# Score masks added by sixteen 32x32 tile products a round instead of four full-array ones

**Profiler page.** The page is one execution under the profiler, slowest core; times in us unless marked ns, Lnnn a source line. Parts: engine busy times, 40 slices in busy tenths (PEclk is TensorE's granted clock), DMA queues, the critical chain, the costliest instruction groups (busy, mean ns, idle before and its releaser), DMA issues.

```text
span 599.6 us, 13543 instructions
## 1 busy us (share of the span) xinstructions
PE 546.7 (91%) x5741; PEld 414.2 (69%) x5742; DVE 352.2 (59%) x670; ACT 278.1 (46%) x498; POOL 114.5 (19%) x125
## 2 busy tenths in 40 slices
PE   4899988999999999999998989999998989999845
PEld 2576655889777656988766658887776568987513
DVE  4877546566564655575654565574654455562697
ACT  0255444523446346342545536342474657336532
POOL 4342100012322100021512000041312001333100
PEclk9999999999999999999999999999999999999979
DMA  9800120010510100100500200203100100000001
GB/s 328 372 2 1 37 71 2 11 62 1 210 39 2 59 14 2 71 1 1 212 1 37 73 1 1 71 1 131 83 1 3 71 1 1 1 0 2 3 1 38
DMA packets 4675, 30.27 MB, mean 50 GB/s; under 512 B 1153, under 2 KB 1665, under 8 KB 2818
## 3 DMA queue, kind: packets, MB, share of 16 engines
q1 hardware_dynamic: 4610, 29.35, 13.0%
HBM read 28.82 MB, written 0.52 MB: 49 GB/s over the span
## 4 chain that ended last, share of the span: by engine, by line
PE 69%; DVE 16%; ACT 10%; issue 3%; POOL 2%; DVEq 0%; POOLq 0%
PE psD L344 15%; PE QD L643 12%; PE psD L656 9%; PE QD L434 6%; DVE AQ L1812 5%; PE QD L472 4%; ACT PTR L1269 3%; PE psD L338 3%; PE QD L420 3%; PE psD L382 2%; ACT hs L1235 2%; PE psD L492 2%; PE psD L513 2%; PE psD L499 2%; DVE MX L1809 2%
## 5 line engine op out<-in xcount | busy, mean ns | idle before, releaser
L1269 ACT ACTIVATE PTR<-QD 128x2048 f32<-128x2048 f32 x40 | 75.1, 1878 | 46.3 <-PE QD L472 30.4
L643 PE MATMUL QD<-HH,WFH 128*128 128x256 f32 x224 | 68.7, 307 | 1.6 <-DVE WFL L1916 1.3
L1812 DVE TENSOR_REDUCE AQ<-QD 128x8 f32<-128x2048 f32 (+1 forms) x24 | 55.0, 2290 | 23.1 <-PE QD L434 22.9
L2519 POOL TENSOR_TENSOR rstd<-ms,mhalf 128x2 f32<-128x2 f32 x26 | 18.8, 722 | 242.2 <-DVE ms L1735 237.1
L643 PE MATMUL QD<-HL,WFH 128*128 128x256 f32 x224 | 63.3, 283 | 0.0
L643 PE MATMUL QD<-HH,WFL 128*128 128x256 f32 x224 | 63.2, 282 | 0.0
L1809 DVE TENSOR_REDUCE MX<-QD 128x16 f32<-128x2048 f32 x16 | 36.7, 2293 | 42.7 <-PE QD L434 42.7
L656 PE MATMUL psD<-WC,HID 128*128 128x256 f32 x256 | 58.0, 379 | 0.0
L2566 POOL TENSOR_SCALAR_AFFINE_SELECT PTR<-PTR 128x1024 f32<-128x1024 f32 (+1 forms) x24 | 34.0, 1418 | 113.9 <-ACT PTR L1269 113.9
L344 PE MATMUL psD<-WAB,hT 128*128 128x256 f32 (+1 forms) x152 | 53.9, 491 | 1.6 <-DVE hT L1750 1.6
L1916 DVE TENSOR_TENSOR WFL<-WC,WFH 128x512 fp32r<-128x512 f32 x64 | 43.3, 687 | 19.1 <-ACT WFH L1315 18.9
(11 more groups left out here) (177 smaller groups left out, 1004.8 us busy)
## 6 DMA issues: line engine op xcount, KB each, us to landing
WC<-in_wc SPq DMA_DIRECT2D x4, 3072.0 KB, 10.8
WAB<-in_wa SPq DMA_DIRECT2D x4, 1024.0 KB, 5.8
WAB<-in_wb SPq DMA_DIRECT2D x4, 1024.0 KB, 4.8
WF<-in_wf SPq DMA_DIRECT2D x1, 3072.0 KB, 23.2
bias<-in_bias SPq DMA_DIRECT2D x4, 512.0 KB, 3.8
WAB<-in_wt SPq DMA_DIRECT2D x1, 1024.0 KB, 4.7
X<-in_x SPq DMA_DIRECT2D x2, 256.0 KB, 2.8
out_x<-X SPq DMA_DIRECT2D x4, 128.0 KB, 2.2
```

Source lines behind the costliest of these rows:

```text
L643: mm = pe.matmul(S[:, w * L:(w + 1) * L], wp[:, m, :], hp[:, k, :], start=(k == 0 and j == 0), stop=(k == KT - 1 and j == 2))
L1269: nc.scalar.activation(PTR[:, r % 2, :], QD[:, :], ACT.Exp, scale=SCALE if r < SELF_ROUNDS else 1.0).then_inc(t_exp, 1)
L1812: v = dve.tensor_reduce(QKR[b][:, t, 0, h, MAXROW].rearrange("p (s r) -> p r s", r=SG_H), QD[:, :].rearrange("p (r s n) -> p r s n", r=4, ...
```

**Timings so far.**

| what | before |
|---|---|
| median of 3 runs | 600.83 us (600.57 to 602.03) |
| the profiled execution | 601.38 us, span 599.6 us |
| TensorE matmul busy | 546.7 us, 91% (5741 instructions) |
| TensorE weight load busy | 414.2 us, 69% |
| VectorE busy | 352.2 us, 59% |
| ScalarE busy | 278.1 us, 46% |
| GpSimd busy | 114.5 us, 19% |
| chain that ended last | TensorE 69%, VectorE 16%, ScalarE 10%, issue 3%, GpSimd 2% |
| mean granted TensorE clock | 0.993 |

**Reference program.**

```python
causal_bias = jnp.where(i[None, :] <= i[:, None], 0.0, NEG)[None, None]
allowed = (j[None, None, :] <= seg_ids[:, :, None]) & (j[None, None, :] > seg_ids[:, :, None] - LOOKBACK)
cross_bias = jnp.where(allowed, 0.0, NEG)[:, None]
for l in range(N_LAYERS):
    ...
    s = jnp.einsum('bhqd,bhkd->bhqk', q, k) * scale + causal_bias     # 256 x 256
    ...
    s = jnp.einsum('bhqd,bhkd->bhqk', qc, kc) + cross_bias           # x hd ** -0.5
    ...
# window attention: query t sees the 16 keys before it
tau = jax.nn.sigmoid(jnp.einsum('bthd,bthwd->bthw', q, nb_k) / SCALE)
```

**Change tried.**

- The causal mask, the cross mask by query, the cross mask by key and, at the end, the window's band are each laid out once so that every strip of 32 partitions holds, for each of the four 32-row output strips `i`, that strip's mask (`maskC`, `maskQ`, `maskK`). TensorE does it with products of columns of the identity, ScalarE copies them out of PSUM. The old by-key mask (`maskT`, one transposition and a VectorE copy) is gone.
- In `scores`, `scores_T` (cross) and `window_scores` the four identity products of 128x128 become sixteen of 32x32: output strip `i` of bank `a` comes from partitions 32a to 32a+31.
- Memory is shared to make room: `MX` loses its sequence axis, `vec` lies in `bias` and is loaded after the last use of the biases, `maskB` and its temporaries lie in `WF`, whose load now waits for the layouts.
- The orders of steps on TensorE, ScalarE and VectorE change in every layer and in the last block.

```diff
+        maskC = sb("maskC", [P, 4 * P], BF16)
+        maskQ = sb("maskQ", [P, 4, 4 * P], BF16)
+        maskK = sb("maskK", [P, 4, 4 * P], BF16)
...
+            def unit(a):
+                return identB[rows(a), a * STRIP:(a + 1) * STRIP]
...
-                for a in range(4):
-                    if cross:
-                        pe.matmul(quad[a].rearrange("p (s n) -> p s n", s=2), identB[:, :],
-                                  maskB[:, 2 * b:2 * b + 2, :].rearrange("p t n -> p (t n)").unsqueeze(1).broadcast_to([P, 2, L]),
-                                  start=True, stop=False, skip_group_check=True)
-                    elif t == 0:
-                        pe.matmul(quad[a].rearrange("p (s n) -> p s n", s=4), identB[:, :],
-                                  causB[:, :].unsqueeze(1).broadcast_to([P, 4, P]), start=True, stop=False, skip_group_check=True)
-                    else:
-                        pe.matmul(quad[a].rearrange("p (s n) -> p s n", s=2)[:, :, P:L], identB[:, :],
-                                  causB[:, :].unsqueeze(1).broadcast_to([P, 2, P]), start=True, stop=False, skip_group_check=True)
+                for i in range(4):
+                    for a in range(4):
+                        S = quad[a][rows(i), :]
+                        if cross:
+                            pe.matmul(S.rearrange("p (s n) -> p s n", s=2), unit(a),
+                                      maskQ[rows(a), i, b * L:(b + 1) * L].unsqueeze(1).broadcast_to([STRIP, 2, L]),
+                                      start=True, stop=False, skip_group_check=True)
+                        elif t == 0:
+                            pe.matmul(S.rearrange("p (s n) -> p s n", s=4), unit(a),
+                                      maskC[rows(a), i * P:(i + 1) * P].unsqueeze(1).broadcast_to([STRIP, 4, P]),
+                                      start=True, stop=False, skip_group_check=True)
+                        else:
+                            pe.matmul(S.rearrange("p (s n) -> p s n", s=2)[:, :, P:L], unit(a),
+                                      maskC[rows(a), i * P:(i + 1) * P].unsqueeze(1).broadcast_to([STRIP, 2, P]),
+                                      start=True, stop=False, skip_group_check=True)
...
-                    for a in range(4):
-                        pe.matmul(quad[a].rearrange("p (s n) -> p s n", s=2), identB[:, :],
-                                  maskT[:, b, :].unsqueeze(1).broadcast_to([P, 2, L]), start=True, stop=False,
-                                  skip_group_check=True)
+                    pe.wait_ge(*emptied(0, "mk3"))
+                    for i in range(4):
+                        for a in range(4):
+                            pe.matmul(quad[a][rows(i), :].rearrange("p (s n) -> p s n", s=2), unit(a),
+                                      maskK[rows(a), i, b * L:(b + 1) * L].unsqueeze(1).broadcast_to([STRIP, 2, L]),
+                                      start=True, stop=False, skip_group_check=True)
...
+            def pick(i):
+                return identB[:, rows(i)]
+
+            def causal_strips():
...
+                for i in range(4):
+                    for a in range(4):
+                        mm = pe.matmul(bank(0, "mc")[rows(a), i * P:(i + 1) * P], pick(i), causB[:, :], start=(i == 0),
+                                       stop=True, skip_group_check=True)
...
+            def query_mask_strips(i):
...
+                for a in range(4):
+                    mm = pe.matmul(bank(0, use)[rows(a), :], pick(i), maskB[:, :, :].rearrange("p t n -> p (t n)"), start=True,
+                                   stop=True, skip_group_check=True)
...
+            def key_mask_strips(i):
...
+                for t in range(4):
+                    for a in range(4):
+                        mm = pe.matmul(bank(0, use)[rows(a), t * P:(t + 1) * P], maskB[:, t, rows(i)], identB[:, :],
+                                       start=(t == 0), stop=True, skip_group_check=True)
...
-                for a in range(4):
-                    pe.matmul(quad[a].rearrange("p (s n) -> p s n", s=4), identB[:, :],
-                              bandB[:, r, :].unsqueeze(1).broadcast_to([P, 4, P]), start=True, stop=False, skip_group_check=True)
+                for i in range(4):
+                    for a in range(4):
+                        pe.matmul(quad[a][rows(i), :].rearrange("p (s n) -> p s n", s=4), unit(a),
+                                  maskQ[rows(a), r, i * P:(i + 1) * P].unsqueeze(1).broadcast_to([STRIP, 4, P]),
+                                  start=True, stop=False, skip_group_check=True)
...
                 norm_T(l, 2, 0)
+                pv(l, 8)
                 scores_T(l, 9)
-                pv(l, 8)
                 gate_up(l, 0, 0)
-                gate_up(l, 0, 1)
-                gate_up(l, 0, 2)
                 outputs_T(l, 8)
                 pv(l, 9)
+                gate_up(l, 0, 1)
+                outputs_T(l, 9)
+                gate_up(l, 0, 2)
                 gate_up(l, 0, 3)
-                outputs_T(l, 9)
                 gate_up(l, 0, 4)
...
+            def query_mask_strips(i):
+                use = f"mq{i}"
+                act.wait_ge(*filled(0, use))
+                nc.scalar.activation(maskQ[:, i, :], bank(0, use)[:, :], ACT.Copy).then_inc(free(0, use), 1)
```

More of the change, by code:

```diff
@@ L400, in quad_free @@
                     quad_use[a] = (sem, value)
+            def unit(a):
+                return identB[rows(a), a * STRIP:(a + 1) * STRIP]
             def scores(l, r):
                 cross, b, t, ss = round_of(r)
+                pe.wait_ge(*emptied(0, "mq3" if cross else "mc"))
                 if cross:
-                    pe.wait_ge(mask_set, 1)
                     pe.wait_ge(*emptied(l, f"tk{b}"))
@@ L446, in maxima_T @@
                     for q in range(QT):
-                        mm = pe.transpose(bank(l, use)[:, q * P:(q + 1) * P], MX[:, b, q, ss[0] // 2, :], ident)
+                        mm = pe.transpose(bank(l, use)[:, q * P:(q + 1) * P], MX[:, q, ss[0] // 2, :], ident)
                 else:
@@ L554, in cross_kT @@
                 mm.then_inc(full(l, use), 1)
-            def mask_by_key():
+            def pick(i):
+                return identB[:, rows(i)]
+            def causal_strips():
                 pe.wait_ge(consts_set, 1)
-                pe.wait_ge(mask_set, 1)
[L560 to L564, removed]
+                next_bank(0, "mc")
+                pe.wait_ge(*free_for(0, "mc"))
+                for i in range(4):
+                    for a in range(4):
+                        mm = pe.matmul(bank(0, "mc")[rows(a), i * P:(i + 1) * P], pick(i), causB[:, :], start=(i == 0),
+                                       stop=True, skip_group_check=True)
+                mm.then_inc(full(0, "mc"), 1)
@@ new lines, in query_mask_strips @@
+            def query_mask_strips(i):
+                use = f"mq{i}"
+                pe.wait_ge(mask_set, 1)
+                next_bank(0, use)
+                pe.wait_ge(*free_for(0, use))
+                for a in range(4):
+                    mm = pe.matmul(bank(0, use)[rows(a), :], pick(i), maskB[:, :, :].rearrange("p t n -> p (t n)"), start=True,
+                                   stop=True, skip_group_check=True)
+                mm.then_inc(full(0, use), 1)
+            def key_mask_strips(i):
+                use = f"mk{i}"
+                pe.wait_ge(mask_set, 1)
+                next_bank(0, use)
+                pe.wait_ge(*free_for(0, use))
+                for t in range(4):
+                    for a in range(4):
+                        mm = pe.matmul(bank(0, use)[rows(a), t * P:(t + 1) * P], maskB[:, t, rows(i)], identB[:, :],
+                                       start=(t == 0), stop=True, skip_group_check=True)
+                mm.then_inc(full(0, use), 1)
@@ new lines, in band_strips @@
+            def band_strips(r):
+                use = f"mw{r}"
+                pe.wait_ge(band_set, 1)
+                next_bank(NL, use)
+                pe.wait_ge(*free_for(NL, use))
+                for i in range(4):
+                    for a in range(4):
+                        mm = pe.matmul(bank(NL, use)[rows(a), i * P:(i + 1) * P], pick(i), bandB[:, r, :], start=(i == 0),
+                                       stop=True, skip_group_check=True)
+                mm.then_inc(full(NL, use), 1)
@@ L794, in layer @@
                 scores(l, 5)
-                cross_kT(l, 0)
+                maxima_T(l, 4)
                 pv(l, 3)
-                maxima_T(l, 4)
+                outputs_T(l, 3)
                 norm_T(l, 1, 0)
@@ L860, in layer @@
                 gate_up(l, 1, 0)
+                gate_up(l, 1, 1)
                 norm_T(l + 1, 0, 0)
-                gate_up(l, 1, 1)
+                gate_up(l, 1, 2)
                 queries_keys(l + 1, 0, 0)
-                gate_up(l, 1, 2)
                 gate_up(l, 1, 3)
+                queries_keys(l + 1, 0, 1)
```

(211 more changed lines are left out.)

378 lines of the change are left out of this document (182 added, 196 removed).

**Outcome.** Run time went down by 2.7%.

The changed kernel took 585.43 us (median of 4 runs) beside 601.25 us for the kernel before: a ratio of 0.973, 95% interval 0.9716 to 0.9743, or 16 us less. One of the four runs had a mean granted clock of 0.846 and took 622.87 us; it is left out of the ratio, and the other three lie from 584.12 to 586.51. The profiled execution took 586.51 us.

The account below looks back on a forecast made before the run. The prediction took TensorE to bound the kernel where the change acts. Mask saving 25, less layouts 3.5, less waits 5, plus orders 1.5 gave 18 us off 600.8: 583 us predicted, range 572 to 595.

Parts of the forecast that it names:

- TensorE bounds the stretches concerned: First layer's cross-attention: TensorE is busy 28.18 of 31.00 us, so its time before a score product counts in both chains.
- Tiles overlap in both directions of the array: Mask steps: the sixteen products on disjoint 32x32 parts overlap across row and column tiles, costing 0.42 us.
- tiles of one row group take turns: Mask steps, strongest contrary case: tiles sharing input partitions run serially, nothing is saved, about 607 us; chance of slower 0.08.
- Saved per mask step: Mask steps before score products: 0.53 us saved on 44 rounds and 0.11 us on 16, 25 us in all.
- The layouts: One-time set-up: about 100 small TensorE products, 3 to 4 us, and eleven ScalarE copies near 0.5 us, partly beside TensorE.
- What comes back as waits: TensorE idle time in the cross-attention stretch grows, as waits for maxima and exponentials return 5 us of the saving.
- The orders: New orders of steps: they may win 1 or 2 us, entered in the sum as 1.5 us.

**Why the prediction was right, and where its sizes were off.**

**Main cause.** The mask steps are shorter on the engine that bounds the kernel: 0.95 us before and 0.37 with sixteen 32x32 products at 512 columns. The whole kernel went from 601.3 to 585.4 us. With the layouts in place and the steps in the order of the kernel before, swapping the four products for sixteen took it from 609.0 to 590.5 us; with the four put back into the changed kernel, it went from 585.4 to 609.5. The set-up of the strip layouts costs 7.3 us of the gain, and the new orders of steps give 4.8 back. The forecast of 583 us had the cause and the direction right; its terms go as follows.

**TensorE bounds the stretches concerned: right.** It was 91% busy before and is 90% after, and mask time taken away or added showed at the end each time, if not in full: issuing the sixteen products twice added 11 us of mask time and 6 us to the kernel.

**Tiles overlap in both directions of the array: right.** Sixteen 32x32 products of 512 columns take 0.37 us, and 0.58 with each of them issued twice, so a second set right behind the first costs 0.21 us. The forecast feared that tiles of one row group take turns; then a set would cost four streams, as the four full products do in their 0.95 us. The Trainium skill, in "TensorE: Matmul & The Clock Gate", part 3, under "Measured speedup vs the span model", puts a pack's span at one product's duration and about 4 ns for each further tile. With the 0.384 us of one product here that makes an estimate of 0.44 us for sixteen, and the trace's 0.44 us agrees.

**Saved per mask step: sized on the wrong quantity.** The forecast took sixteen start intervals of 0.026 us, 0.42 us, for wide and narrow steps alike, and saved 0.53 and 0.11 us. Measured are 0.37 and 0.26 us, so 0.59 and 0.27, 30 us of TensorE time where 25 were forecast. The step's cost follows its width: with the products issued twice the second set adds 0.21 us at 512 columns and, the 16 narrow steps taking 7.0 us in place of 5.3, (7.0 - 5.3) / 16 = 0.11 at 256. The rest, 0.37 - 0.21 = 0.16 and 0.26 - 0.11 = 0.15 us, is paid once a step. The Trainium skill, in "TensorEngine Tiling (Array Packing)", under "Key Properties", says that changing the tiling mode drains TensorE. That a fixed 0.15 us stands on each step agrees with it, but no run here separates a drain from the latency of a first product.

**The layouts: half of their true price.** The forecast took 3.5 us, TensorE's part (4.3 us by the trace), and put ScalarE's eleven copies and every wait for them at nothing in its sum. Added alone to the kernel before, the layouts cost 7.3 us, 6.2 of it in the first layer. TensorE waited 3.29 us for the causal mask to exist, which put the first projection back by 1.8 us, and before the first cross scores it stood behind the layouts and then 1.63 us for ScalarE; those scores began 5.7 us late. What they cost in the new orders was not measured.

**What comes back as waits: 5 us forecast; 11 didn't arrive with the order of steps of the kernel before and 7 with the new one**, that is the 30 us of the mask steps less the 18.8 and 23.1 us that the swap of the products gave. This term missed most, and it was not all waits. In the three layers after the first, in the new orders, 14.0 of 20.9 us arrived in the profiled executions. Idle time took only 1.9 us. Two falls of the granted clock from 2.4 towards 1.2 GHz, beside waits of about 1.5 us, took some 3; the forecast didn't think of the clock at all. And a tenth of a us just ahead of some 15 mask steps took 1.5.

**The orders: 1 to 2 us forecast, 4.8 measured** with the sixteen products, and 0.5 us (within the uncertainty of zero) with four. The profiled executions with sixteen products differ by 4.8 us in the first layer and by nothing in the next three, but each has two falls of the granted clock ahead of the last block, of 1.5 to 1.6 us each and not in the same layers. With the falls taken off, the estimate is 3.3 us in the first layer and 1.4 in the next three. With the old order the causal layout waited 3.29 us; with the new one VectorE makes its mask early enough, and the layout at 7.43 us doesn't wait. How the rest divides was not tried.

Forecast was 25 - 3.5 - 5 + 1.5 = 18 us; measured, in the same order of terms, 30 - 7.3 - 11.2 + 4.8 = 16.3 us, where the 11.2 is what the other terms leave over. The cause and the direction were foreseen; the nearness of 585.4 to 583 was luck, since the terms were off by 3 to 6 us each and the misses cancelled.

**What to carry to other kernels.**

A product whose stationary operand is an identity can be cut into blocks that each use one 32x32 part of the array; if the operand can be laid out once in every strip, sixteen such products cost here about one stream of their columns and a fixed 0.15 us instead of four streams. Price the one-time layout by its waits (does its input exist yet, is the engine that copies it free) as well as by its busy time: 7.3 us here, with 4.3 us of TensorE work. When a bounding engine's work shrinks, look at the granted clock behind the waits that remain: a wait that grows from 1.0 to 1.5 us may cost more than its own length.

**What the runs showed of the hardware that was not expected.**

- Sixteen products that each use a 32x32 part of the array, four to each row group and four to each column group, with 512 bf16 columns each: 0.37 us from the first to the next group's start; a second set behind it 0.21 us.
- The granted clock fell behind a wait of 1.54 us at 347.23 and not behind one of 1.53 us at 222.73, so the length of the wait alone does not decide it. In the kernel with sixteen products and the old order it fell behind two such waits of 1.53 us, at 100.67 and 227.15. A fall stretched 3.03 us of the same work to 4.49 to 4.67. The profiled execution of the changed kernel, with a mean granted clock of 0.982, took 586.51 us; two others, with 0.990 and 0.991, took 584.12 and 584.36.
- Full-array products just ahead of a step of sixteen 32x32 products held TensorE some 0.1 us longer than ahead of a full-array step: eight products 1.92 us and 1.83. Behind products of a 128x32 part no such difference shows.
